# Four gated pair layers: second normalisation and output part rebuilt, third layer centred by a matmul, masks divided anew

## The diff under test

Some partial sums of the second norm are written to PSUM, and so is the deviation in layers 0, 2 and 3. In layer 2 the subtraction of the mean is gone; a matrix that centres and applies the gain (made once, `w_last`) is multiplied behind the transposes, and the old projection follows the gate. Layers 0, 2 and 3 take three chunks of the multiplication ahead of the outputs and the others between them. The last variance of the group norm goes through fewer dependent steps. VectorE masks halves 13 and 15, GpSimd the other 14. The copies of prepared output weights move from VectorE to ScalarE.

```diff
-            return (2, 3) * (T // 2) if GATE_FROM_PRODUCT[l] else (2, 3, 2, 3, 6, 7, 2, 3)
+            return (2, 3) * (T // 2) if GATE_FROM_PRODUCT[l] else (2, 6, 7, 2, 6, 7, 2, 6)
+        def parts_bank(l):
+            bank = ps[:, 0 if GATE_FROM_PRODUCT[l] else 3]
+            return [bank[:, N * n:N * (n + 1)] for n in (1, 2, 3)]
+        def rs2_bank(l):
+            return None if GATE_FROM_PRODUCT[l] else ps[:, 3, 0:N]
...
         # GpSimd
+            pool.tensor_tensor(g_last[:], ident, g_out[:, last_layer:last_layer + 1].broadcast_to([P, P]),
+                               ALU.mult).then_inc(s_g_last, 1)
...
-                    for n in range(2 * T - 1):
+                    for n in range(2 * T):
+                        if n in MASKED_BY_DVE:
+                            continue
...
-                for t in range(T if GATE_FIRST[l] else 0):
-                    pool.wait_ge(s_mean2, 1)
-                    i = slice(IC * t, IC * (t + 1))
-                    pool.tensor_tensor(z2[:, i], product[:, i], mean2[:, i].unsqueeze(2).broadcast_to([P, IC, C]),
-                                       ALU.subtract).then_inc(s_centred, 1)
...
         # ScalarE
+                    act.wait_ge(s_wps, 3)
+                    act.activation(w_last[:], in_ps[:, 2, 0:P], ACT.Copy).then_inc(s_w_last, 1)
...
+                if l == 0:
+                    act.wait_ge(s_wps, 4)
+                    for k in range(LAYERS):
+                        if not GATE_FIRST[k]:
+                            act.activation(w_out[:, k].rearrange("p g c -> p (g c)"), pos_ps[:, 0, P * k:P * (k + 1)], ACT.Copy)
...
         # VectorE, group norm
-                for n in range(ROOT_STEPS):
-                    after_last()
-                    root_step(n, gvar[:], [groot[:, k] for k in range(4)], gpow[:])
                 after_last()
-                mark(vector.tensor_scalar(gscale[:], gpow[:], ROOT, None, ALU.mult))
-                vector.scalar_tensor_tensor(gbias[:], gmean[:], -ROOT, gpow[:], ALU.mult, ALU.mult).then_inc(s_gnorm, 1)
+                n = mark(vector.tensor_scalar(guess.bitcast(I32), gvar[:].bitcast(I32), -0.5, GUESS, ALU.mult, ALU.add))
+                mark(vector.tensor_scalar(gvar_b[:], gvar[:], STEP_B ** 2, None, ALU.mult))
...
+                mark(vector.scalar_tensor_tensor(gscale[:], guess, 5.0, step_scale, ALU.add, ALU.mult))
+                vector.scalar_tensor_tensor(gbias[:], guess, 5.0, step_bias, ALU.add, ALU.mult).then_inc(s_gnorm, 1)
...
         # VectorE, second norm
-                sums(0, 2, 0)
-                n = sums(2, 4, 1)
-                squares(3, 0)
+                sums(0, 2, in_psum[0])
+                n = sums(2, 4, part[:, 0, 0])
+                squares(3, in_psum[2])
                 vector.wait_ge(dve, n)
-                add(sums2[:, 0, 0], part[:, 0, 0], part[:, 0, 1])
+                add(in_psum[1], part[:, 0, 0], in_psum[0])
...
+                n_total = add(total, sums2[:, 0, 1], sum_ps)
+                n_sq = add(total_sq, part[:, 1, 1], in_psum[2])
+                n_mean = mark(vector.scalar_tensor_tensor(var2[:], total, -1.0 / C ** 2, total, ALU.mult, ALU.mult))
+                squares(7, part[:, 1, 2])
+                n_both = mark(vector.scalar_tensor_tensor(var2[:], total_sq, 1.0 / C, var2[:], ALU.mult, ALU.add))
...
+                        root_step(n, var2[:, i], steps, rs2_bank(l)[:, i], s_rs2)
...
-                    if GATE_FIRST[l]:
-                        vector.wait_ge(s_centred, t + 1)
-                        now = z2
-                    else:
-                        now = product
                     i = slice(IC * t, IC * (t + 1))
-                    vector.tensor_tensor(z2[:, i], now[:, i], rs2[:, i].unsqueeze(2).broadcast_to([P, IC, C]),
+                    vector.tensor_tensor(z2[:, i], product[:, i], rs2_of_dve[:, i].unsqueeze(2).broadcast_to([P, IC, C]),
                                          ALU.mult).then_inc(s_z2, 1)
...
-                at_once = 3 if GATE_FIRST[l] else T - POOL_NORMS[l]
+                at_once = T if GATE_FROM_PRODUCT[l] else 3
...
                     if GATE_FIRST[l]:
-                        vector.wait_ge(s_z2T, T * l + t + 1)
...
-                        vector.tensor_tensor(u[:, t % 2], z2T[:, t % 2], chunk(gateT, t), ALU.mult).then_inc(s_u, 1)
+                        vector.scalar_tensor_tensor(u[:, t % 2], out_ps[:, t % 2], b_out[:, l:l + 1], chunk(gateT, t),
+                                                    ALU.add, ALU.mult).then_inc(s_u, 1)
...
+                    if t + at_once < T - POOL_NORMS[l]:
+                        norm_product(t + at_once)
...
         # TensorE
+            def centre_last():
+                pe.wait_ge(s_g_last, 1)
+                pe.matmul(in_ps[:, 2, 0:P], centre, g_last[:], start=True, stop=True).then_inc(s_wps, 1)
...
+                    weights = w_last[:] if GATE_FIRST[l] else w_out[:, l].rearrange("p g c -> p (g c)")
+                    pe.matmul(out_ps[:, t % 2], weights, z2T[:, t % 2], start=True, stop=True).then_inc(s_out, 1)
...
                 for t in range(T):
-                    if GATE_FIRST[l]:
-                        if t + 2 < T:
-                            normed_back(t + 2)
-                        project_last(t)
-                        continue
                     project_out(t)
                     if t + 2 < T:
                         normed_back(t + 2)
+                    if GATE_FIRST[l] and t >= 1:
+                        project_last(t - 1)
...
+                if GATE_FIRST[l]:
+                    project_last(T - 1)
```

More of the change, by code:

```diff
@@ L68 @@
 GATE_FIRST = (False, False, True, False)
+MASKED_BY_DVE = (13, 15)
 NW = 2 * O + C
@@ L111, in build @@
         w_product_gate = sb("w_product_gate", [P, G, C])
-        norm_gain = sb("norm_gain", [P, 1])
+        g_last = sb("g_last", [P, P])
+        w_last = sb("w_last", [P, P])
         shift = sb("shift", [P, LAYERS])
@@ L132, in build @@
         sums2 = sb("sums2", [P, 2, 2, N])
-        mean2 = part[:, 0, 2]
         var2 = sb("var2", [P, N])
@@ L141, in build @@
         gvar = sb("gvar", [P, 1])
-        groot = sb("groot", [P, 4, 1])
-        gpow = sb("gpow", [P, 1])
+        groot = sb("groot", [P, 5, 1])
+        gvar_b = sb("gvar_b", [P, 1])
         gscale = sb("gscale", [P, 1])
@@ L209, in build @@
         s_rs2 = sem("s_rs2")
-        s_mean2 = sem("s_mean2")
-        s_centred = sem("s_centred")
+        s_rs2_pool = sem("s_rs2_pool")
+        s_g_last = sem("s_g_last")
+        s_w_last = sem("s_w_last")
         s_z2 = sem("s_z2")
@@ L230, in gate_banks @@
         def gate_banks(l):
-            return (2, 3) * (T // 2) if GATE_FROM_PRODUCT[l] else (2, 3, 2, 3, 6, 7, 2, 3)
-        def outs_before(l):
-            return T * sum(not first for first in GATE_FIRST[:l])
+            return (2, 3) * (T // 2) if GATE_FROM_PRODUCT[l] else (2, 6, 7, 2, 6, 7, 2, 6)
[4 more added lines that the diff above has]
+            return None if GATE_FROM_PRODUCT[l] else ps[:, 3, 0:N]
         def by_position(a):
@@ L284, in _ @@
             pool.wait_ge(s_const, 48)
+            last_layer = GATE_FIRST.index(True)
+            pool.tensor_tensor(g_last[:], ident, g_out[:, last_layer:last_layer + 1].broadcast_to([P, P]),
+                               ALU.mult).then_inc(s_g_last, 1)
             pool.wait_ge(s_w_in, 16)
@@ L336, in _ @@
                     pool.tensor_tensor(sq2_sum[:, (n + 1) % 2], now, sq2[:, b % SQ], ALU.add).then_inc(s_sq2, 1)
-                for t in range(T if GATE_FIRST[l] else 0):
-                    pool.wait_ge(s_mean2, 1)
-                    i = slice(IC * t, IC * (t + 1))
-                    pool.tensor_tensor(z2[:, i], product[:, i], mean2[:, i].unsqueeze(2).broadcast_to([P, IC, C]),
-                                       ALU.subtract).then_inc(s_centred, 1)
                 for t in range(T - POOL_NORMS[l], T):
                     if t == T - POOL_NORMS[l]:
-                        pool.wait_ge(s_rs2, 2 * (l + 1))
+                        pool.wait_ge(s_rs2_pool, sum(n > 0 for n in POOL_NORMS[:l + 1]))
                     i = slice(IC * t, IC * (t + 1))
@@ L446, in _ @@
                     act.activation(sq2[:, b % SQ], bank.rearrange("p c i -> p i c"), ACT.Square).then_inc(s_prodsb, 1)
+                if l == 0:
[3 more added lines that the diff above has]
+                            act.activation(w_out[:, k].rearrange("p g c -> p (g c)"), pos_ps[:, 0, P * k:P * (k + 1)], ACT.Copy)
+                            last = act.activation(out_shift[:, k:k + 1], shift_ps[:, k:k + 1], ACT.Identity,
+                                                  bias=out_bias[:, k:k + 1])
+                    last.then_inc(s_wout, 1)
                 def product_back(t):
@@ L454, in normed_back @@
                     act.wait_ge(s_z2ps, T * l + t + 1)
[L456 to L459, removed]
-                    if GATE_FIRST[l]:
```

(125 more changed lines are left out.)

## The program it belongs to

```python
def layer(x, ...):                              # x: (128, 128, 32), with 32 groups _gn norms each channel
    z = layer_norm(_gn(x)) * g_in + b_in        # over the 32 channels
    a = (z @ wa + ba) * sigmoid(z @ wga + bga) * mask
    b = (z @ wb + bb) * sigmoid(z @ wgb + bgb) * mask
    t = einsum('ikc,jkc->ijc', a, b)            # 32 products of 128 x 128
    n = layer_norm(t) * g_out + b_out           # the second norm, over channels
    # layers 0 and 3:  x + (n @ wo + bo) * sigmoid(z @ wg + bg)
    # layer 1:         x + t + sigmoid(t @ og + ogb) * (n @ wo + bo)
    # layer 2:         x + (n * sigmoid(z @ wg)) @ wo      (the gate comes before the projection)
```

## The kernel as it stood

| what | before |
|---|---|
| time, median of 3 runs (lowest to highest) | 335.95 us (334.98 to 336.05) |
| the profiled execution | 334.49 us, span 332.7 us |
| busy: TensorE / VectorE / ScalarE / GpSimd | 274.1 / 270.5 / 182.2 / 145.6 us |
| chain that ended last | VectorE 57%, TensorE 28%, ScalarE 8% |
| adds at L708 on 128 x 128: two SBUF operands (`sums<-part`) / one operand in PSUM (`sums<-sums,ps`) | 741 / 274 ns mean |
| subtraction on GpSimd in layer 2 (L341), from 227.02 us | 8 in 8.13 us |
| multiplication by the deviation begins, layers 0 to 3 (L766) | 71.94, 150.91, 236.78, 314.57 us |

### One profiled run, no edit

How to read it: one execution, slowest core, us unless ns; L and a number is a source line. 1 busy time by engine, 2 the same in 40 slices (tenths; PEclk the granted TensorE clock), 3 DMA queues, 4 the chain that set the end, 5 groups by cost and what they waited for, 6 DMA issues and landing times.

```text
span 332.7 us, 4873 instructions
## 1 busy us (share of the span) xinstructions
PE 274.1 (82%) x1604; PEld 190.6 (57%) x1604; DVE 270.5 (81%) x777; ACT 182.2 (55%) x315; POOL 145.6 (44%) x128
## 2 busy tenths in 40 slices
PE   5798878999778977967997897897476779999984
PEld 2576665955346865935544676592342357769542
DVE  4679996799879994798587899579898689965984
ACT  1158654954058753963604775495254268658641
POOL 0303777637401677671740167767265000004376
PEclk9859999999999999997999999999589999999999
DMA  7400000000000000000000000000000000000005
GB/s 240 148 1 2 0 0 3 2 1 0 0 2 0 2 2 0 3 0 0 0 3 0 0 2 1 2 0 0 0 1 2 0 1 2 0 2 0 3 33 219
DMA packets 3050, 5.63 MB, mean 17 GB/s; under 512 B 465, under 2 KB 593, under 8 KB 3026
## 3 DMA queue, kind: packets, MB, share of 16 engines
q1 hardware_dynamic: 3026, 5.33, 4.6%
HBM read 3.23 MB, written 2.10 MB: 16 GB/s over the span
## 4 chain that ended last, share of the span: by engine, by line
DVE 57%; PE 28%; ACT 8%; issue 4%; DMA 2%; SPq 1%; DVEq 0%
DVE operands L627 8%; DVE zp L619 6%; PE ps L996 5%; DVE rs L595 5%; PE ps L889 4%; PE ps L987 4%; PE ps L945 3%; DVE bn L775 3%; PE ps L865 3%; DVE root L514 2%; PE ps L919 2%; DVE sums L708 2%; DVE part L700 2%; DVE operands L797 2%; DVE operands L766 2%
## 5 line engine op out<-in xcount | busy, mean ns | idle before, releaser
L328 POOL TENSOR_TENSOR operands<-operands,mask 128x512 f32<-128x512 f32 x45 | 57.1, 1285 | 67.0 <-DVE operands L627 42.8
L889 PE MATMUL ps<-w_operand,zT 64*128 64x256 f32 x512 | 66.1, 394 | 3.1 <-DVE operands L627 2.6
L889 PEld LDWEIGHTS ps<-w_operand,zT 64*128 64x128 f32 x512 | 50.4, 190 | 12.3 <-issue 9.6
L627 DVE TENSOR_TENSOR operands<-ps,sig 128x512 f32<-128x512 f32 x64 | 42.1, 683 | 11.2 <-ACT sig L390 11.2
L390 ACT ACTIVATE sig<-ps 128x512 f32<-128x512 f32 x64 | 38.1, 595 | 20.5 <-PE ps L889 20.5
L371 ACT ACTIVATE xg<-xT,gbias,gscale 128x512 f32<-128x512 f32 (+1 forms) x32 | 24.9, 779 | 35.3 <-DVE gbias L583 35.3
L358 POOL TENSOR_TENSOR xT<-xT,operands 128x512 f32<-128x512 f32 x28 | 35.7, 1297 | 17.2 <-ACT operands L468 12.9
L865 PE MATMUL ps<-const,xg 128*128 128x128 f32 x256 | 37.9, 297 | 4.9 <-ACT xg L371 2.5
L865 PEld LDWEIGHTS ps<-const,xg 128*128 128x128 f32 x256 | 33.2, 204 | 12.5 <-DVE xg L586 5.2
L987 PEld LDWEIGHTS ps<-const,operands 128*128 128x128 f32 x128 | 17.2, 157 | 30.7 <-issue 18.4
L873 PE MATMUL ps<-const,zp 128*128 128x128 f32 x128 | 22.0, 290 | 15.2 <-DVE zp L619 14.3
(11 more groups left out here) (102 smaller groups left out, 474.5 us busy)
## 6 DMA issues: line engine op xcount, KB each, us to landing
xT<-in_x SPq DMA_DIRECT2D x8, 256.0 KB, 4.5
out<-xT SPq DMA_DIRECT2D x8, 256.0 KB, 2.0
w_in_raw<-in_w_in SPq DMA_DIRECT2D x1, 320.0 KB, 5.2
w_out_raw<-in_w_out SPq DMA_DIRECT2D x1, 320.0 KB, 5.6
const<-in_const SPq DMA_DIRECT2D x1, 259.0 KB
mask<-in_mask SPq DMA_DIRECT2D x1, 192.0 KB, 5.3
vec<-in_vec SPq DMA_DIRECT2D x1, 10.5 KB
bias_row<-in_bias SPq DMA_DIRECT2D x1, 2.5 KB
```

The costliest lines, as they stand in the source:

```text
L328: pool.tensor_tensor(half, half, m, ALU.mult).then_inc(s_masked, 1)
L627: vector.tensor_tensor(to, half_of(h, 0), sig[:, h].rearrange("p b (o g) -> p b o g", g=G), ALU.mult).then_inc(s_op, 1)
L889: last = pe.matmul(to, z, w_operand[own, l], start=True, stop=True)
```

## Measured

The kernel now needs 3.0% less time.

The changed kernel took 326.01 us (median of 4 runs, 323.61 to 327.32), the kernel before 335.93 us beside it: ratio 0.9703, 95% interval 0.9643 to 0.9762. The profiled execution was the shortest of the four, 323.61 us with a span of 321.6 us against 332.7 us before.

What follows compares the result with a forecast made beforehand. VectorE was taken to set the end where the change acts, with layer 2's new chunks TensorE bound. Layer gains and the group-norm root, less about 0.6 us lost, summed to about 11.5 us: 324.5 us, range 320.5 to 328.5.

Steps and rivals of the forecast that it cites:

- Layer 2, about 8 us: Layer 2 without the subtraction: transposes start near 230.5 us, eight chunks at 2.2 us end near 249 instead of 257.2.
- A price read from a mean: VectorE multiplications: 688 ns with one operand in PSUM, 964 ns with both in SBUF.
- Layers 0 and 3, 1.0 to 1.5 us each: Layers 0 and 3: no five slow VectorE multiplications before the first output, TensorE reaches its pace sooner; 1.0 to 1.5 us each.
- Layer 1, about 1 us: Layer 1: GpSimd's additions stay, but one slow add gone and an earlier start give about 1 us.
- Group-norm root: Group norm of each layer: as many instructions but fewer in series, about 0.2 us gained a layer.
- Start and masks: One more matmul and copy at the start, second mask on VectorE mostly in idle time: about 0.6 us lost.

Runs made afterwards that it cites:

- the third layer's part alone: Kernel before with layer 2's GpSimd subtraction gone, centring by the prepared matrix behind the transposes, gate ahead of the old projection: 330.19 us, ratio 0.9810.

## Afterwards

### Why the prediction was right, and where its steps missed

**The main cause.** The third layer (layer 2) no longer subtracts the mean on GpSimd while VectorE works out the second norm's deviation in short steps. From the first product to the end of that layer the trace went from 44.54 to 36.59 us, 7.95 of the 11.1 us between the two profiled executions. Two runs show it from both sides: this part of the change alone gave 36.52 us there, and eight useless subtractions of the old shape added to the changed kernel gave 44.35 us there and a time of 334.29 us instead of 326.01.

**How it works.** While GpSimd works from SBUF, a VectorE step with two SBUF inputs waits for it: each pair of steps (one for each half of the positions) took about 2 us beside the eight subtractions and 0.3 without them. Steps from SBUF to SBUF with a single tensor input wait as well, 2.06 us a pair against 0.31. Steps with an operand in PSUM do not: in the changed kernel a multiplication by the deviation in PSUM took 0.68 us, 13 times beside GpSimd and 5 times without. Nor do reductions, 0.67 us beside GpSimd's adds and without them. The Trainium skill (SBUF — State Buffer, section Who interferes with whom) says that VectorE and GpSimd share one pair of SBUF ports, that a VectorE instruction with two SBUF inputs contends with a GpSimd instruction that reads SBUF, and that tensor_scalar can do so in its 2-port modes while a reduction never does; the trace agrees, with the durations just named.

**Layer 2, about 8 us: right.** The prediction had TensorE free of its 7.10 us of idleness, at 2.2 us a chunk, bound by two projections. It measured 2.16 us with TensorE busy throughout, and the stretch gained 7.95. A term it did not name is inside: TensorE used to restart at 1.2 GHz behind the idleness, which with the useless subtractions put back went with 0.9 us of added time after the first multiplication.

**A price read from a mean.** The prediction put a VectorE multiplication with one operand in PSUM at 688 ns and one with both in SBUF at 964 ns. The 964 is a mean: six in layers 0 and 3 waited for GpSimd and took 1.53 us, the other twelve, layer 1's eight among them, took 0.68. So the operand in PSUM is worth 0.85 us where GpSimd is in the way, and nothing elsewhere. The forecast counted five slow multiplications in each of layers 0 and 3; three were slow, and the five together took 5.96 us where five at the mean make 4.82. With all partial sums and the deviation put back into SBUF, layers 0, 2 and 3 lost 1.45 us together.

**Layers 0 and 3, 1.0 to 1.5 us each for taking fewer slow multiplications ahead of the first output: right in layer 3 (1.23), too much in layer 0 (0.59).** The first output of layer 0 did come 1.5 us sooner behind the first product, at 19.22 instead of 20.75 us. But the fourth multiplication now waits behind that output, and the transposes behind it, as the chain of waits of the changed kernel shows:

```profile
74.64 0.75 DVE operands L808
75.39 0.60 DVE operands L779
76.04 0.66 PE ps L1005 x4
76.70 0.88 PE ps L1019 x2
```

So the third output is only 0.59 us earlier behind the first product (22.25 instead of 22.84 us), and that is what is left at the end. Layer 3 loses as much on the same way (first output 2.11 us sooner, third 1.18). Layer 0 had less to gain from the start: before the change its multiplications began only 0.9 us later behind the first product than layer 3's (15.18 against 14.32 us) but its transposes 1.6 us later (16.73 against 15.15), so less of the slow multiplications lay on the path.

**Layer 1, about 1 us: this step failed.** Its "one slow add gone and an earlier start" brought the multiplication forward by only 0.49 us behind the first product (18.80 instead of 19.29), for GpSimd's additions there still held up four groups of steps until they were done. And none of it reached the end: the last stretch took 41.84 us instead of 41.18. TensorE idles for the deviation in either kernel (4.50 us before, 4.01 after) and restarts at 1.2 GHz. Windows of TensorE from its restart, before and then after (PE busy, clock, DMA share, GB/s):

```profile
151.00:155.00 4.00, 3.35 (x11) 0.57 0.00 0
155.00:159.00 4.00, 4.00 (x23) 1.00 0.00 0
```

```profile
149.00:153.00 4.00, 3.44 (x10) 0.50 0.00 0
153.00:157.00 4.00, 4.00 (x17) 0.76 0.00 0
```

In this execution the full clock came back later. That the change causes this isn't shown, and the other traces speak against it: either program came with either clock. With the layer's old program, the stretch took 41.18 us at a mean granted clock of 0.79 over the 8 us from the restart (the kernel before) and 42.61 at 0.58 (the third layer's part alone). With its new program, it took 41.14 at 0.79 (useless subtractions added in layer 2), and 41.84 at 0.63 and 41.97 at 0.61 (the changed kernel, and the one with the old group-norm root). At like clocks the change in layer 1 was thus worth between nothing and about 0.7 us; the 0.66 us lost in the profiled execution go with its clock. These are single traces.

**Group-norm root (the shorter chain for the inverse deviation of the first norm), 0.2 us a layer: the direction right, the term undersized by more than half.** It measured 0.45 us a layer and 0.52 in layer 0; with the old root put back these stretches grew by 1.78 us together and the time by 1.87. Six steps in series instead of nine, with three that fill the waits of others, save more than the prediction allowed for: a step in the old series came every 0.19 us.

**Start and masks (a matmul and a copy more at the start, one more masked half on VectorE), 0.6 us lost: not found.** No run undid them alone. First piece to first product is the same in layers 2 and 3 within 0.02 us. In layers 0 and 1 it differs by -0.83 and +0.78 us, and there TensorE's clock differs: 0.68 before and 0.89 after from 14 to 30 us, and 1.00 before and 0.83 after over the 10 us from the start of layer 1's group norm.

**The sum.** 11.5 us was forecast, 9.9 us was measured in the medians and 11.1 in the profiled executions. The term that carries it was right in cause and size. That the rest came out close is partly luck: in the traces layers 0, 1 and 3 gave 1.2 us instead of about 3.5, and the group-norm root and the start 1.9 instead of 0.2. By time, the third layer's part alone gave 6.0 us, and undoing the PSUM operands and the root cost 2.15 and 1.87. The last two are no larger than the spread of the changed kernel's four runs (323.61 to 327.32 us), so their size rests on the stretches of the traces. That the third layer alone gave 6.0 us in time but 8.02 in its own stretch fits the clock in other layers of its trace; four runs don't settle it.

### What to carry to other kernels

Look for short VectorE steps on the critical chain that stretch to the length of one GpSimd instruction each (here 0.2 us became about 1.05): then take the GpSimd work out of that stretch (here TensorE did it in a matmul) or put one operand into PSUM. Before taking a mean for the price of an instruction, see whether it mixes those beside GpSimd with those alone. A step that frees an engine earlier is worth only what the next wait lets through: layer 2 gave all of it, layer 0 0.59 of 1.53 us, and layer 1 0.49 us earlier and nothing sure at its end. Where TensorE idles ahead of a stage, look at the granted clock behind it: in the kernel before it was 0.57 over the 4 us behind 4.50 us of idleness in layer 1, and 0.50 behind 7.10 in layer 2.

### What the runs showed of the hardware

GpSimd's own pace hardly suffered from VectorE's short steps: beside them its eight subtractions took 8.13 us in the kernel before and 8.09 when added to the changed kernel with output that nothing reads, 1.04 to 1.05 us for nearly every one. Its multiplications of the same shape took 1.05 us each beside VectorE multiplications that read PSUM. Each VectorE step beside the subtractions, meanwhile, waited for about one of them. Against long VectorE multiplications from SBUF GpSimd did suffer: 4.48 us instead of 3.06 for three, with all partial sums and the deviation put back into SBUF.

The largest scatter between the six traces is TensorE's clock early in layer 0: the full clock was back before 20 us of the span in two traces, soon after 20 in one, at 25 in the kernel before, and only after 25 in two. First piece to first product of layer 0, with the same program up to there, took 41.54 us in the changed kernel and 44.81 with all partial sums in SBUF: 3.3 us, a third of this change's gain. The Trainium skill (TensorE: Matmul & The Clock Gate, section What's actually happening) says that the gate's timing isn't tied to the kernel's start, so that one kernel has a different number of slow matmuls from run to run; these two traces of one program agree.
